# Dividing softmax probabilities on GpSimd, pair by pair, ahead of their transposes

## What was changed

The reciprocals are now taken pair by pair (`rd0` to `rd3`), and GpSimd multiplies the probabilities of a pair by them in place (`pn0` to `pn3`), while they are token-major and before TensorE transposes them. The transposes of a pair wait for that product instead of the exponential. The spread denominators, their transposes and their copy are gone; ScalarE copies `av` out of PSUM where VectorE multiplied it. `av` now waits for the copy of pair 3 itself. The order of turns on every engine is new, with new start offsets.

```diff
 PE_STEPS = ["xT", "qT", "kT", "tok", "s1a", "s1b", "cum", "gcT", "o1", "shift", "tok2", "s2a", "s2b", "o2", "cproj",
-            *layered(["hT", "v", "qk", "qkT", "sA", "sB", "p0", "p1", "p2", "p3", "rdT", "av", "wo",
+            *layered(["hT", "v", "qk", "qkT", "sA", "sB", "p0", "p1", "p2", "p3", "av", "wo",
                       "xs", "h2T", "w1g", "w1a", "w1g2", "w1a2", "w2"])]
 ACT_STEPS = ["XT", "QT", "QmT", "KT", "K2T", "Ktok", "egate", "lnG", "eL", "GcT", "K2tok",
-             *layered(["hT", "v", "sq", "qT", "kT", "e0", "e1", "e2", "e3", "p0", "p2", "rdT", "h2T", "gelu", "gelu2"])]
+             *layered(["hT", "v", "sq", "qT", "kT", "e0", "e1", "e2", "e3", "p0", "p2", "oT", "h2T", "gelu", "gelu2"])]
 DVE_STEPS = ["ln0_stats", "ln0_agg", "ln0_eps", "X", "Qm", "bd1", "K2T_1", "K2T",
              "rdot", "rsum", "gsum", "e1", "sig", "G", "R", "A1a", "A1b",
              "Lmin", "Lclip", "Gc", "rGc", "u", "O1", "dS1", "S1", "En",
              "A2a", "A2b", "O", "dS2", "S2", "lnc_stats", "lnc_agg", "lnc_eps", "lnc", "mid_x",
              "lnz_stats", "lnz_agg", "lnz_eps", "z",
-             *layered(["ss", "ss_clip", "t1", "t2", "rot", "kn", "sc8", "m0", "nb0", "m1", "nb1", "m2", "nb2",
-                       "m3", "nb3", "p1", "p3", "rden", "oT", "x", "st_a", "st_b", "ln_agg", "ln_eps", "hn",
+             *layered(["ss", "ss_clip", "t1", "t2", "rot", "kn", "sc8", "m0", "nb0", "m1", "nb1", "rd0", "m2", "nb2", "rd1",
+                       "m3", "nb3", "rd2", "p1", "rd3", "p3", "x", "st_a", "st_b", "ln_agg", "ln_eps", "hn",
                        "hid", "hid2", "x2"]),
              "lnf_stats", "lnf_agg", "lnf_eps", "lnf", "out"]
 POOL_STEPS = ["XT_halo", "ln0_rstd", "gdot", "XT_keep", "O1_halo", "gcb", "Vu", "acc", "bd2", "O1_keep",
               "lnc_rstd", "lnz_rstd",
-              *layered(["halo", "keep", "rnorm", "rdb", "ln_rstd", "xb2"]), "lnf_rstd"]
+              *layered(["halo", "keep", "rnorm", "pn0", "pn1", "pn2", "pn3", "ln_rstd", "xb2"]), "lnf_rstd"]
 
 
 STAGES = ([(s, None) for s in ("ln0", "xT", "qT", "kT", "tok", "s1a", "s1b", "cum", "gcT", "o1", "shift", "tok2",
                                "s2a", "s2b", "o2", "cproj")]
           + [(s, l) for l in range(DEPTH) for s in (
-              "tab", "h", "v", "qk", "rot", "qkT", "sA", "sB", "p0", "p1", "p2", "p3", "rdT", "av", "wo",
+              "tab", "h", "v", "qk", "rot", "qkT", "sA", "sB", "p0", "p1", "p2", "p3", "av", "wo",
               "xs", "h2T", "w1g", "w1a", "w1g2", "w1a2", "w2")] + [("out", None)])
 
 
 THREADS = {"A": 0, "B": 1, "C": 2, "D": 3}
 PERIOD = {
...
 }
 BEGIN = {
-    "sp": {"A": (2, 1), "B": (0, 1), "C": (2, 1), "D": (4, 0)},
-    "pool": {"A": (2, 1), "B": (20, 0), "C": (4, 1), "D": (20, 0)},
-    "act": {"A": (0, 1), "B": (35, 0), "C": (7, 1), "D": (35, 0)},
-    "pe": {"A": (0, 1), "B": (48, 0), "C": (6, 1), "D": (47, 0)},
-    "dve": {"A": (1, 1), "B": (55, 0), "C": (10, 1), "D": (54, 0)},
+    "sp": {"A": (1, 1), "B": (2, 1), "C": (4, 0), "D": (4, 0)},
+    "pool": {"A": (2, 1), "B": (28, 0), "C": (25, 0), "D": (26, 0)},
+    "act": {"A": (0, 1), "B": (38, 0), "C": (32, 0), "D": (35, 0)},
+    "pe": {"A": (0, 1), "B": (0, 1), "C": (42, 0), "D": (46, 0)},
+    "dve": {"A": (2, 1), "B": (66, 0), "C": (56, 0), "D": (59, 0)},
 }
 
 
@@ -181,7 +181,6 @@
         gdot = gcb = OT = hn
         values = [t[:, :, 0:3:2, :] for t in VE]
         qrT = [b[:, 0:INNER].rearrange("p (t n) -> p t n", t=AT) for b in qT]
-        rdb = rdT = [b[:, 0:INNER] for b in qT]
         qkrot = [b[:, 0:1024] for b in big]
         oT = [b[:, 512:1024].rearrange("p (t n) -> p t n", t=AT) for b in big]
 
@@ -494,13 +493,16 @@
                     pool.wait_ge(dve_done[u], at(dve_done, u, f"ss_clip_{l}"))
                     g.tensor_tensor(rnorm[u][:, :], ssq[u][:, :], mhalf[:, :], ALU.pow).then_inc(*I(u, f"rnorm_{l}"))
                     yield
-                elif s == "rdT":
-
-                    pool.wait_ge(dve_done[u], at(dve_done, u, f"rden_{l}"))
-                    g.tensor_tensor(rdb[u].rearrange("p (h d) -> p h d", h=AH),
-                                    rden[u][:, :, None].to_broadcast([P, AH, AD]),
-                                    ones[:, None, 0:AD].to_broadcast([P, AH, AD]),
-                                    ALU.mult).then_inc(*I(u, f"rdb_{l}"))
+                elif s in ("p0", "p1", "p2", "p3"):
+
+                    i = int(s[1])
+                    pool.wait_ge(dve_done[u], at(dve_done, u, f"rd{i}_{l}"))
+                    keys = seen(u, l, prog.first[u])[1]
+                    n = P * (keys.stop - keys.start)
+                    p = big[u][:, 512 * i:512 * i + 512].rearrange("p (h n) -> p h n", h=2)[
+                        :, :, P * keys.start:P * keys.stop]
+                    g.tensor_tensor(p, p, rden[u][:, 2 * i:2 * i + 2, None].to_broadcast([P, 2, n]),
+                                    ALU.mult).then_inc(*I(u, f"pn{i}_{l}"))
                     yield
                 elif s == "xs":
                     rstd_of(u, f"ln_rstd_{l}")
@@ -619,9 +621,9 @@
                              for t in (big[u][:, 512 * i:512 * i + 512], S[:, 0:BANK]))
                     A(p, pT, ACT.Copy).then_inc(*I(u, f"p{i}_{l}"))
                     yield
-                elif s == "rdT":
-                    act.wait_ge(pe_done[u], at(pe_done, u, f"rdT_{l}"))
-                    A(rdT[u], S[:, BANK:1024], ACT.Copy).then_inc(*I(u, f"rdT_{l}"))
+                elif s == "av":
+                    act.wait_ge(pe_done[u], at(pe_done, u, f"av_{l}"))
+                    A(oT[u], S[:, 0:INNER].rearrange("p (t n) -> p t n", t=AT), ACT.Copy).then_inc(*I(u, f"oT_{l}"))
                     yield
                 elif s == "h2T":
                     act.wait_ge(pe_done[u], at(pe_done, u, f"h2T_{l}"))
@@ -838,7 +840,7 @@
                 elif s in ("p0", "p1", "p2", "p3"):
 
                     i = int(s[1])
-                    pe.wait_ge(act_done[u], at(act_done, u, f"e{i}_{l}"))
+                    pe.wait_ge(pool_done[u], at(pool_done, u, f"pn{i}_{l}"))
                     if i < 2:
                         pe.wait_ge(dve_done[u], at(dve_done, u, f"m3_{l}"))
                     else:
@@ -852,15 +854,9 @@
                             ins = tr(S[:, c0:c0 + P], big[u][:, p0:p0 + P], ident[:, :])
                     ins.then_inc(*I(u, f"{s}_{l}"))
                     yield
-                elif s == "rdT":
-                    pe.wait_ge(dve_done[u], at(dve_done, u, f"p3_{l}"))
-                    pe.wait_ge(pool_done[u], at(pool_done, u, f"rdb_{l}"))
-                    for t in range(AT):
-                        ins = tr(S[:, BANK + t * P:BANK + (t + 1) * P], rdb[u][:, t * P:(t + 1) * P], ident[:, :])
-                    ins.then_inc(*I(u, f"rdT_{l}"))
-                    yield
                 elif s == "av":
                     pe.wait_ge(act_done[u], at(act_done, u, f"p2_{l}"))
+                    pe.wait_ge(dve_done[u], at(dve_done, u, f"p3_{l}"))
                     slots, keys = seen(u, l, prog.first[u])
                     for t in range(AT):
                         for n in range(keys.start, keys.stop):
@@ -873,7 +869,7 @@
                     ins.then_inc(*I(u, f"av_{l}"))
                     yield
                 elif s == "wo":
-                    pe.wait_ge(dve_done[u], at(dve_done, u, f"oT_{l}"))
+                    pe.wait_ge(act_done[u], at(act_done, u, f"oT_{l}"))
                     for t in range(AT):
                         ins = mm(S[:, BANK:BANK + D], oT[u][:, t, :], wo_s[l][:, t, :], start=t == 0, stop=t == AT - 1)
                     ins.then_inc(*I(u, f"wo_{l}"))
@@ -983,6 +979,11 @@
                 dve.wait_ge(dve_done[u], at(dve_done, u, step + "_1"))
                 v.reciprocal(t, t).then_inc(*I(u, step))
 
+            def reciprocal_sums(u, l, i):
+                dve.wait_ge(act_done[u], at(act_done, u, f"e{i}_{l}"))
+                heads = slice(2 * i, 2 * i + 2)
+                v.reciprocal(rden[u][:, heads], den[u][:, heads]).then_inc(*I(u, f"rd{i}_{l}"))
+
             def stage(s, l, u):
                 S = psum[u]
                 if s == "ln0":
@@ -1128,11 +1129,16 @@
                     yield
                 elif s in ("sA", "sB"):
 
-                    dve.wait_ge(pe_done[u], at(pe_done, u, f"{s}_{l}"))
                     if s == "sA":
+                        dve.wait_ge(pe_done[u], at(pe_done, u, f"sA_{l}"))
                         dve.wait_ge(dve_done[u], at(dve_done, u, f"sc8_{l}"))
                     slots, keys = seen(u, l, prog.first[u])
                     for n, i in enumerate(PAIRS[s]):
+                        if s == "sB":
+                            reciprocal_sums(u, l, n)
+                            yield
+                            if n == 0:
+                                dve.wait_ge(pe_done[u], at(pe_done, u, f"sB_{l}"))
                         settle(u)
                         for r in range(2):
```

(23 more changed lines are left out.)

## What the kernel has to compute

```python
def local_attention(q, k, v):
    ...
    sim = jnp.einsum('bhwid,bhwjd->bhwij', bq, bk)
    ...
    sim = jnp.where(mask, -jnp.finfo(sim.dtype).max, sim)
    attn = jax.nn.softmax(sim, axis=-1)
    out = jnp.einsum('bhwij,bhwjd->bhwid', attn, bv)
    return out.reshape(b, h, n, d)

def _layer(x, wqkv, qs, ksc, wo, lg, lb, w1, b1, w2, b2):
    ...
    o = local_attention(q, k, v)
    o = o.transpose(0, 2, 1, 3).reshape(b, n, INNER)
    x = x + o @ wo
    ...
for l in range(DEPTH):
    x = _layer(x, wqkv[l], ...)
```

## Where the time went without the edit

| | |
|---|---|
| median of 3 runs | 2104.53 us (2103.66 to 2107.07) |
| profiled execution, its own time | 2105.03 us |
| its span | 2103.1 us |
| mean granted TensorE clock | 0.989 |
| TensorE matmul busy | 1983.0 us, 94% |
| VectorE busy | 1612.1 us, 77% |
| ScalarE busy | 1028.9 us, 49% |
| GpSimd busy | 637.1 us, 30% |

### Its profile

The page is one execution under the profiler, slowest core; times in us unless marked ns, Lnnn a source line. Parts: engine busy times, 40 slices in busy tenths (PEclk is TensorE's granted clock), DMA queues, the critical chain, the costliest instruction groups (busy, mean ns, idle before and its releaser), DMA issues.

```text
span 2103.1 us, 44216 instructions
## 1 busy us (share of the span) xinstructions
PE 1983.0 (94%) x14704; PEld 1448.1 (69%) x14704; DVE 1612.1 (77%) x4864; ACT 1028.9 (49%) x2535; POOL 637.1 (30%) x898
## 2 busy tenths in 40 slices
PE   5899999999999999999999999999999999999998
PEld 3576776687656876668766687656876668766776
DVE  4976889768887578875788757887578875898755
ACT  2345544546345453454534545345453454634644
POOL 3422234313332223322233312333123331343211
PEclk8999999999999999999999999999999999999999
DMA  6000100011000110001100011000110001100010
GB/s 213 1 21 31 44 21 21 1 44 39 14 22 1 44 40 14 22 1 44 40 14 22 1 44 40 14 22 1 44 40 14 22 1 44 39 14 21 1 44 28
DMA packets 46589, 60.24 MB, mean 29 GB/s; under 512 B 11964, under 2 KB 28944, under 8 KB 46352
## 3 DMA queue, kind: packets, MB, share of 16 engines
q1 hardware_dynamic: 41744, 53.03, 7.4%
q10 hardware_dynamic: 4608, 4.20, 0.6%
HBM read 19.43 MB, written 4.19 MB: 11 GB/s over the span
## 4 chain that ended last, share of the span: by engine, by line
PE 42%; issue 31%; DVE 16%; POOL 8%; ACT 2%; DMA 0%; POOLq 0%; DVEq 0%; SPq 0%; ACTq 0%
PE psum L913 6%; PE psum L869 5%; PE psum L927 4%; PE psum L811 4%; PE psum L878 4%; PE psum L852 3%; PE psum L834 3%; PE psum L801 2%; DVE big L966 2%; ACT big L526 2%; PE psum L665 2%; DVE zz L1097 1%; DVE big L1113 1%; PE psum L859 1%; POOL rstd L403 1%
## 5 line engine op out<-in xcount | busy, mean ns | idle before, releaser
L526 ACT ACTIVATE big<-big,gr 128x256 f32<-128x256 f32 (+1 forms) x512 | 294.4, 579 | 80.8 <-DVE gr L1146 78.6
L913 PEld LDWEIGHTS psum<-hT,w 128*128 128x128 f32 x2560 | 302.4, 191 | 36.6 <-issue 31.7
L913 PE MATMUL psum<-hT,w 128*128 128x128 f32 x2560 | 323.8, 278 | 1.1 <-ACT hT L526 0.9
L403 POOL TENSOR_TENSOR rstd<-ve,mhalf 128x1 f32<-128x1 f32 x192 | 112.8, 587 | 632.7 <-DVE ve L958 436.4
L495 POOL TENSOR_TENSOR zz<-zz,mhalf 128x16 f32<-128x16 f32 x64 | 186.3, 2911 | 180.6 <-DVE zz L1100 180.6
L811 PE MATMUL psum<-wqkv,hT 128*128 128x512 f32 x512 | 232.4, 596 | 0.0
L526 ACT ACTIVATE big<-psum 128x1024 f32<-128x1024 f32 (+2 forms) x192 | 134.6, 714 | 158.6 <-PE psum L811 137.9
L1199 DVE SCALAR_TENSOR_TENSOR big<-psum,b1a,big 128x128 f32<-128x128 f32 (+1 forms) x384 | 116.2, 344 | 117.1 <-ACT big L526 89.6
L1140 DVE CUSTOM_DVE_ANT_0 big<-psum,band 128x256 f32<-128x256 f32 (+1 forms) x512 | 187.2, 403 | 19.9 <-issue 19.5
L927 PE MATMUL psum<-w,big 128*128 128x256 f32 (+1 forms) x768 | 192.9, 393 | 1.0 <-DVE big L1199 1.0
L526 ACT ACTIVATE big<-psum,b1g 128x128 f32<-128x128 f32 (+1 forms) x384 | 111.6, 367 | 152.5 <-PE psum L919 105.5
(11 more groups left out here) (146 smaller groups left out, 3824.4 us busy)
## 6 DMA issues: line engine op xcount, KB each, us to landing
K<-K SPq DMA_DIRECT2D x64, 256.0 KB, 2.3
V<-V SPq DMA_DIRECT2D x64, 256.0 KB, 2.5
K<-x SPq DMA_DIRECT2D x32, 128.0 KB, 2.3
x<-x SPq DMA_DIRECT2D x32, 128.0 KB, 2.3
out<-V ACTq DMA_DIRECT2D x32, 128.0 KB, 1.7
wqkv<-wqkv SPq DMA_DIRECT2D x2, 1536.0 KB
w<-w SPq DMA_DIRECT2D x2, 1364.0 KB
w<-w SPq DMA_DIRECT2D x2, 640.0 KB
```

The lines of the kernel that those rows point to most:

```text
L403: g.tensor_tensor(rstd[u][:, :], ve[u][:, :], mhalf[:, 0:1], ALU.pow).then_inc(*I(u, name))
L526: return nc.scalar.activation(out_, in_, func, **kw)
L913: ins = mm(S[:, c + n * P:c + (n + 1) * P], w1_s[l][:, k, o + j * P:o + (j + 1) * P], hT[u][:, k, 1:P + 1], start=k == 0, stop=k == KD - 1)
```

## Measured

Change in run time: +1.9%.

The changed kernel took 2146.07 us (2144.01 to 2147.49) against 2104.83 us: 1.0194 times as long, with an interval of 1.0176 to 1.0212. It is 41 us slower, where 38 us faster was forecast, and it lies outside the range of 2045 to 2108 us.

The account below looks back on a forecast made before the run. The prediction took TensorE to bound the kernel: 2104.5 us, less 39.7 for removed transposes and 4 of recovered wait, plus 6 for exposed products, gave 2066.8, say 2067 us. The range was 2045 to 2108 us.

Parts of the forecast that it names:

- TensorE bounds the kernel, so its removed work comes off the time: Whole kernel: TensorE busy 1983.0 of 2103.1 us, so its own work counts first, other engines only where TensorE would wait.
- The transposes are worth 39.7 us: On TensorE: the 256 denominator transposes hold 39.7 us of matmul time, all of which goes, with no matmul added.
- A third of the 12.2 us wait for the broadcast tile comes back, 4 us: TensorE idled 12.2 us before the denominator transposes, waiting for GpSimd's broadcast tile; a third, 4 us, was counted as saved.
- VectorE loses 44 us and gains 34: On VectorE: 64 multiplications go (44.2 us) and 192 small reciprocals come, some 34 us at 178 ns each.
- GpSimd has room, at 40% of the span: On GpSimd: broadcasts of 70.9 us go, 256 products of about 280 us come; busy from 637 to about 850 us.
- 6 us for what the products expose: Between exponential and transposes: four threads hide most of each product's 1.1 us; 64 layers at 0.1 us, 6 us, show.
- Nothing for the new order: The new order of turns on the engines was charged no time.
- The strongest way to end slower: Products queue on GpSimd and delay each layer's last pair; 1.1 us exposed gives about 2131 us; chance of slower 0.12.
- the 43.7 us: The forecast saving on TensorE: 39.7 us of denominator transposes and 4 us of the wait before them.

## Review

### Why the prediction was wrong

The main cause of the measured 41 us is that GpSimd's 256 large products stretch VectorE's instructions, which the prediction took at their old lengths. With each product replaced by a power of four elements that keeps GpSimd busy equally long (260 us) in the same place, the changed kernel took 2101.0 us instead of 2146.1: 45 us. In the changed kernel an instruction of VectorE that reads and writes SBUF took 1.06 us when it met a product and 0.34 us otherwise; the two-element bias products (the scaled row maxima), which the change leaves alone, went from a mean of 178 to 286 ns, and back to 176 with the powers. VectorE's busy time was 1636 us with products and 1563 with powers. TensorE takes its turns in a fixed order, so late VectorE results show as its idle time: 167.6 us with products, 140.3 with powers, and its waits for two of VectorE's results, a copy and a product, were 24.5 us with products and 7.7 with powers. TensorE was also busy 14.5 us longer on the same matmuls, at a mean granted clock of 0.974 against 0.979 (0.989 before the change); by these two clocks the time lost to the lower one differs by some 12 us, an estimate. The two differences, 27.3 and 14.5 us, are the 41.8 us between the two spans. The amount of idle time alone does not set the clock: with the changed work in the old order of turns TensorE was idle for 195.3 us at a clock of 0.988.

The Trainium skill has this rule in "SBUF — State Buffer", section "Who interferes with whom": VectorE shares a pair of SBUF ports with GpSimd; a VectorE instruction with two SBUF inputs blocks against a GpSimd instruction that reads SBUF, and one in a two-port mode, which a tensor_scalar can enter, blocks against GpSimd too. By that rule, the trace agrees: the normalization of 128x128, a tensor_scalar, was stretched when its input was in SBUF (0.34 to 1.06 us) and kept its 0.40 us inside a product when it was in PSUM. The page also says that the pair is held for the whole instruction. The measurement differs for a GpSimd instruction that computes long on little data: powers of 1.03 us left the bias products at 176 ns.

Point by point:

- **TensorE bounds the kernel, so its removed work comes off the time.** This held. With 192 of the 256 transposes left out of the kernel before and nothing else changed, it was 20.4 us faster, and TensorE's busy time fell by 20.2 us.
- **The transposes are worth 39.7 us.** Probably too much. At the measured 0.11 us each, 256 are worth about 27 us, an estimate that carries the price of 192 to all. The first of each run of four was not taken away, so up to 39 us (20.4 and the 18.7 that the rest still showed) is not ruled out. The trace of the kernel before speaks for the low end: its other matmuls alone keep TensorE busy for 1957.5 us, 25.5 less than all.
- **A third of the 12.2 us wait for the broadcast tile comes back, 4 us.** Not tested alone; TensorE's idle time rose in every run of the changed work.
- **VectorE loses 44 us and gains 34.** The reciprocals came cheaper than the 34 us: 37.9 us for 256, where the 64 wider ones that they replace took 12.5. The failing step is that all other instructions of VectorE were taken at their old durations. It stood at 1636 us, not 1602, and at 1563 with powers: the old durations had some stretch in them too, from the broadcasts that went. A scaling of 8 elements, 0.165 us at the median, took 1.01 us beside a broadcast in the trace of the kernel before, so the stretch could be seen there.
- **GpSimd has room, at 40% of the span.** True (38%) and beside the point: what counted was not its own time but what VectorE could not do meanwhile.
- **6 us for what the products expose.** The way was named (a product between exponential and transposes), and that part is cheap: cut from 128x512 to two elements the products gave 49 us, of which the 0.8 us that each was shorter is 3.6 us by the run with powers, within the noise. The 6 us left out the stretch, 45 us.
- **Nothing for the new order.** Its share is partly open. A third order of turns brought the same work to 2120 us, but with powers the new and the third order took 2101 and 2102 us, and the old work gained nothing from such a search (2107 us). So an order decides how much of the stretch shows, 45 or 18 us. Both searches also added loads of activation tables on ScalarE, and what these cost was not measured. The old work put into the new order took 2180 us and the changed work put into the old order 2171, each with inserted turns whose price is not known.
- **The strongest way to end slower**, products queueing on GpSimd and delaying the last pair, at 2131 us: right side, wrong mechanism. TensorE waited for products 12 times, 16.8 us in all, and 15 times, 11.8 us, for powers of the same length. An exposed wait that cancels the 43.7 us would be 0.68 us at each of 64 layer passes, not 0.75.

The sum as measured: -27 for the transposes, +45 for the stretch, and +21 to 23 that is left over, the changed work without stretch at 2101 us against 2107 - 27 (the kernel before took 2107 us beside that run). It is less certain than the 45, as it rests on the estimate of 27. That remainder is in TensorE's idle time (120 to 140 us) and its clock (0.989 to 0.979); how it divides between the reciprocals in the chain, the later value product and the orders, no run separates.

### What to carry to other kernels

Before work is moved to GpSimd, list VectorE's instructions that read SBUF beside it and look in the trace for one that runs at two lengths; a low busy share of GpSimd says nothing about this. Price a removed group of overlapped matmuls by what TensorE's busy time would lose, not by the group's own busy time; and take even that within one order of turns only, as the same matmuls at the same clock (0.979) took 1960 us in one order and 1980 in another. When an order of turns is changed together with the work, test the work in a second order: here the order decided whether the same stretch cost 18 or 45 us.

### What the runs showed of the hardware that was not expected

- A product of 128x512 on GpSimd holds up some of VectorE's SBUF instructions until it ends, even one of two elements per partition (0.16 to 0.96 us); a power of four elements that lasts as long (1027 ns against 1068) does not. Not held up were a reciprocal of two elements in SBUF (0.15 us), statistics from SBUF (0.28 us) and a normalization from PSUM (0.40 us).
- At the end of a loop iteration TensorE's queue paused for 2.48 us with nothing to wait for, in the changed kernel shortly ahead of a wait of 2.80 us for a product.
- During that wait of 2.80 us, at about 1048 us, TensorE's granted clock fell from 1.00 to 0.50, and it was back at 1.00 in the window from 1060 us. Over the whole kernel the mean clock fell from 0.989 to 0.974, while with the changed work in the old order of turns, idle for 195.3 us, it was 0.988.
